# Batches of 112 and 96 rows, piece loads over four groups, and the plane copy on ScalarE, in a graph network of three layers

**Trace summary.** The page is one execution under the profiler, slowest core; times in us unless marked ns, Lnnn a source line. Parts: engine busy times, 40 slices in busy tenths (PEclk is TensorE's granted clock), DMA queues, the critical chain, the costliest instruction groups (busy, mean ns, idle before and its releaser), DMA issues.

```text
span 6458.6 us, 73312 instructions
## 1 busy us (share of the span) xinstructions
PE 3000.9 (46%) x8058; PEld 1656.1 (26%) x8058; DVE 3995.7 (62%) x5440; ACT 350.3 (5%) x542; POOL 4582.0 (71%) x4701
## 2 busy tenths in 40 slices
PE   5555555423333345544444444444644444444444
PEld 4222222211121123322222222222322222222222
DVE  5888887755555556555555555555665555555555
ACT  1000000000000000000000000000000000000001
POOL 7777777765454465777777777777777777777776
PEclk6666666655555566665566566656666666666566
DMA  5233332222122221222222222222222222222221
GB/s 141 53 76 74 75 76 66 55 55 45 50 50 48 52 61 43 48 48 48 47 50 47 47 49 47 47 47 48 49 47 50 48 48 47 47 48 47 47 50 35
DMA packets 518884, 347.93 MB, mean 54 GB/s; under 512 B 247275, under 2 KB 410445, under 8 KB 517909
## 3 DMA queue, kind: packets, MB, share of 16 engines
q0 software_dynamic: 150080, 154.46, 12.6%
q1 hardware_dynamic: 292752, 155.24, 9.4%
q10 hardware_dynamic: 75536, 33.46, 2.1%
HBM read 304.24 MB, written 38.36 MB: 53 GB/s over the span
## 4 chain that ended last, share of the span: by engine, by line
POOL 46%; issue 19%; SPq 18%; DVE 8%; DMA 6%; PE 3%; DVEq 0%; ACT 0%; ACTq 0%; POOLq 0%
POOL p_src L1068 46%; SPq L626 8%; DMA pool_sb<-in_edge_f 3%; SPq L622 2%; SPq L854 2%; SPq L809 1%; DVE pool_sb L1844 1%; DMA state<-state 1%; DVE work_ps L1945 1%; DVE folds L1980 1%; SPq L877 1%; DMA p_src<-p_tab 1%; SPq L868 1%; DVE p_src L1942 1%; SPq L813 1%
## 5 line engine op out<-in xcount | busy, mean ns | idle before, releaser
L1068 POOL DMA_INDIRECT p_src<-p_tab,idx_all x4603 | 4488.9, 975 | 1766.6 <-issue 1399.4
L1942 DVE TENSOR_TENSOR p_src<-work_ps,p_src 128x512 f32<-128x512 f32 x602 | 415.7, 691 | 1723.7 <-DMA p_src<-p_tab,idx_all 1415.6
L1238 PE MATMUL bank<-hot,folds 128*128 128x96 f32 x2408 | 621.0, 405 | 1619.4 <-DVE folds L1980 1613.6
L1219 PE MATMUL work_ps<-w_edges,msg 128*128 128x512 f32 x1204 | 1057.3, 977 | 25.7 <-DMA windows_sb<-q_tab 25.7
L1238 PEld LDWEIGHTS bank<-hot,folds 128*128 128x128 f32 x2408 | 500.0, 288 | 1889.3 <-DVE folds L1980 1830.5
L1975 DVE SCALAR_TENSOR_TENSOR work_ps<-work_ps,rel 128x1024 f32<-128x1024 f32 x602 | 741.5, 1232 | 20.8
L1945 DVE TENSOR_TENSOR work_ps<-p_src,bank 128x1024 f32<-128x1024 f32 x602 | 739.8, 1229 | 20.5
L1980 DVE TENSOR_REDUCE folds<-work_ps 128x256 f32<-128x1024 f32 x602 | 730.2, 1213 | 0.0
L1232 PE MATMUL bank<-hot,enc_w 128*16 128x96 f32 x832 | 150.8, 326 | 1058.8 <-DVE folds L1980 1058.8
L1294 PE MATMUL bank<-state,gate_w 128*128 128x468 f32 x324 | 254.2, 882 | 639.7 <-DVE chunk_sum L2000 336.2
L1844 DVE COPY_PREDICATED pool_sb<-dst_i,pool_sb 100x1095 f32<-100x1095 uint8 (+21 forms) x264 | 303.9, 1151 | 196.9 <-DMA pool_sb<-in_edge_f 185.1
(11 more groups left out here) (227 smaller groups left out, 2222.0 us busy)
## 6 DMA issues: line engine op xcount, KB each, us to landing
p_src<-p_tab ACTq DMA_DIRECT2D x9408, 0.2 KB
p_src<-p_tab SPq DMA_DIRECT2D x9408, 0.2 KB
p_src<-p_tab,idx_all POOLq DMA_INDIRECT x4666, 3.9
msg<-pack_edges SPq DMA_DIRECT2D x98, 256.0 KB
pick<-pack_rel_tab SPq DMA_DIRECT2D x196, 96.0 KB
msg<-in_edge_k SPq DMA_DIRECT2D x52, 256.0 KB
pick<-rel_tab SPq DMA_DIRECT2D x104, 96.0 KB
windows_sb<-q_tab ACTq DMA_DIRECT2D x304, 24.0 KB
```

The source lines that it names most:

```text
L1068: pool.indirect_dma_start(out=p_src[r][0:rows, t, :], out_offset=None, in_=p_tab[l][0:NODES, :], in_offset=bass.IndirectOffsetOnAxis(ap=id ...
L1219: nc.tensor.matmul(edge_ps[k % 2], attrs[n % 2][:, s, :], w1_edges[:, l, :], start=True, stop=True)
L1238: last = nc.tensor.matmul(fold_ps, folds[:, b, :], hot_all[n % 2][:, s * BLOCKS + b, 1:WINDOW + 1], start=(b == 0), stop=(b == BLOCKS - 1))
L1942: nc.vector.tensor_tensor(rows, edge_ps[k % 2], rows, ALU.add).then_inc(with_edge, 1)
```

**Starting point.**

- median of 3 runs: 6450.19 us (6450.04 to 6456.7)
- profiled execution, time: 6460.33 us
- profiled execution, span: 6458.6 us
- GpSimd busy: 4582.0 us (71%)
- VectorE busy: 3995.7 us (62%)
- TensorE busy: 3000.9 us (46%)
- ScalarE busy: 350.3 us (5%)
- chain that ended last: GpSimd 46%, issue 19%, SyncE's queue 18%, VectorE 8%, DMA 6%

**Computes.**

```python
h = x @ enc_W + enc_b
for l in range(3):
    cat = concatenate([h[src], h[dst], edge_attr_16], -1)          # [212500, 144]
    m = relu(cat @ msg_W1[l] + msg_b1[l]) @ msg_W2[l] + msg_b2[l]
    agg = segment_sum(m, dst, 12500)
    h = gru_cell(agg, h, gru_Wih[l], gru_Whh[l], gru_bih[l], gru_bhh[l])
out = layernorm(x + relu(h @ ro_W1 + ro_b1) @ ro_W2 + ro_b2)
```

**Modification.** The batches become 112 and 96 rows, 208 in all, and the scratch tensors are as long; the rows past the last unit hold padding. The last copy of each plane goes from VectorE to ScalarE, with a semaphore `turns`. The four loads of a piece (25 steps' indices and destinations), until now issued in one group, are issued one in each of four groups, starting four groups (before: two) ahead of the step in which their masks are made, which moves back by 12 steps (the last piece: 16). The checks at the start also cover the odd last unit.

```diff
-BATCHES = ((0, 100), (100, PACKS - 100))
+WHOLE_LEAST = len(MOST) + 1
+BATCHES = ((0, 112), (112, 96))
+PACK_ROWS = sum(count for _, count in BATCHES)
...
-PREP_OPS = (33, 34)
-PLANE_OPS = SHIFTS + 1
+PREP_OPS = (33, 33)
+PLANE_OPS = SHIFTS
...
         def piece_made_at(q):
-            return (0, PIECE_PACKS * (q + 1) + 20) if q < PIECES_ALL - 1 else (1, 20)
+            return (0, PIECE_PACKS * (q + 1) + 32) if q < PIECES_ALL - 1 else (1, 36)
...
-            return l, m // GROUP - 2
+            return l, m // GROUP - 2 * BLOCKS
...
             def pack_store(batch, at):
...
-                sp.wait_ge(press, pressed_by(FIRST_JOB + batch * BATCH_GROUPS + at))
+                sp.wait_ge(turns, nth_plane(batch, at) + 1)
...
             def pack_load(batch, at):
...
                     sp.wait_ge(press, pressed_by(FIRST_JOB + batch * BATCH_GROUPS + at - 2))
+                    if at - 2 >= PREP_GROUPS or at == 0:
+                        sp.wait_ge(turns, nth_turn(batch, at - 2) + 1)
...
-            def piece_load(q):
+            def piece_load(q, part):
...
-                for b in range(BLOCKS):
-                    half = slice(b * RUN, (b + 1) * RUN)
+                b = part % BLOCKS
+                half, here = slice(b * RUN, (b + 1) * RUN), slice(b * RUN * 128, (b + 1) * RUN * 128)
+                if part < BLOCKS:
                     sp.dma_start(idx_all[:, first:end, half].bitcast(I32), ...
+                else:
                     sp.dma_start(pieces_i[q % 2][:, 0:end - first, half], ...
...
                         for q in range(PIECES_ALL):
-                            if piece_loaded_at(q) == (l, g):
-                                piece_load(q)
+                            at_l, at_g = piece_loaded_at(q)
+                            if l == at_l and 0 <= g - at_g < 2 * BLOCKS:
+                                piece_load(q, g - at_g)
...
+            def turn_plane(group):
+
+                batch, at = job(group)
+                if batch is None or at < PREP_GROUPS:
+                    return
+                count, n = BATCHES[batch][1], nth_plane(batch, at)
+                s = at % 2 ^ 1
+                act.wait_ge(press, pressed_by(group))
+                act.wait_ge(packed, 16 * n)
+                if at == PREP_GROUPS:
+                    nc.scalar.copy(turned[0:count, 0:BLOCKS * 128],
+                                   plane_i[s][0:count, 0:STEP].rearrange("p (c g) -> p c g", g=RUN)[:, :, 0]).then_inc(turns, 1)
+                else:
+                    what, home = (plane[s], turned) if at > PREP_GROUPS + 1 else (plane_i[s], turned_i)
+                    nc.scalar.copy(home[0:count].rearrange("p (b g r) -> p b g r", b=BLOCKS, g=RUN),
+                                   what[0:count, 0:STEP].rearrange("p (b r g) -> p b g r", b=BLOCKS, g=RUN)).then_inc(turns, 1)
...
+                        if l == 0 and m % GROUP == GROUP - 1:
+                            turn_plane(m // GROUP)
                         for c, j in chunk_stages(l, m):
                             fast_chunk(l, c, j)
...
-                else:
-                    dve.wait_ge(packed, 16 * n)
-                    if at == PREP_GROUPS:
-                        squeeze(nc.vector.tensor_copy(turned[0:count, 0:BLOCKS * 128], ...))
-                    else:
-                        home = turned if at > PREP_GROUPS + 1 else turned_i
-                        squeeze(nc.vector.tensor_copy(home[0:count].rearrange("p (b g r) -> p b g r", b=BLOCKS, g=RUN), ...))
```

More of the change, by code:

```diff
@@ L93 @@
 PACK_SLACK = 40.0
-PACK_LAST = EDGES - (PACKS - 1) * PACK
 PACK_WIDE = PACK + 16
@@ L137, in build @@
         rel_tab = nc.dram_tensor("rel_tab", [BLOCKS, STEPS * 128], F32).ap()
[L138 to L142, removed]
+        pack_rel = nc.dram_tensor("pack_rel", [PACK_ROWS, STEP], I32).ap()
+        pack_src = nc.dram_tensor("pack_src", [PACK_ROWS, STEP], I32).ap()
+        pack_src_t = nc.dram_tensor("pack_src_t", [PACK_ROWS, STEP], I32).ap()
+        pack_rel_tab = nc.dram_tensor("pack_rel_tab", [BLOCKS, PACK_ROWS * 128], F32).ap()
+        pack_edges = nc.dram_tensor("pack_edges", [PACK_ROWS, 128, 128], F32).ap()
         ident = sb("ident", [128, 128], BF16)
@@ L296, in build @@
         pair_rise = pool_sb[0:PAIRED + 1, STEP:STEP + PACK].bitcast(BF16)
-        measured = run_counts[0:PAIRED, 0:2 * (len(MOST) + len(LEAST))].rearrange("p (j i) -> p j i", j=2)
+        measured = run_counts[0:PAIRED + 1, 0:2 * (len(MOST) + len(LEAST))].rearrange("p (j i) -> p j i", j=2)
         pair_flags = sb("pair_flags", [128, 5])
@@ L435, in build @@
         packed_whole = sem("packed_whole")
+        turns = sem("turns")
         pack_idx_in = sem("pack_idx_in")
@@ L580, in nth_plane, with nth_turn @@
             return batch * (BATCH_GROUPS - PREP_GROUPS) + at - PREP_GROUPS
+        def nth_turn(batch, at):
+            return nth_plane(batch, at) if at >= 0 else nth_plane(batch - 1, at + BATCH_GROUPS)
         def nth_load(batch, at):
@@ L855, in pack_load @@
                                  io["edge_f"][f:f + 1, edges].rearrange("o (u e) -> (o u) e", e=PACK)).then_inc(plane_in[at % 2 ^ 1], 16)
-            def piece_load(q):
+            def piece_load(q, part):
                 first, end = packs_of(q)
[L860 to L863, removed]
-                for b in range(BLOCKS):
-                    half = slice(b * RUN, (b + 1) * RUN)
+                if part == 0:
+                    sp.wait_ge(packed_whole, 16 * (2 if end <= BATCHES[0][1] else 4))
+                    sp.wait_ge(joined, end)
+                    if q >= 2:
+                        sp.wait_ge(remasked, q - 1)
+                b = part % BLOCKS
+                half, here = slice(b * RUN, (b + 1) * RUN), slice(b * RUN * 128, (b + 1) * RUN * 128)
+                if part < BLOCKS:
                     sp.dma_start(idx_all[:, first:end, half].bitcast(I32),
-                                 pack_src[first:end, b * RUN * 128:(b + 1) * RUN * 128].rearrange("u (r g) -> r u g", g=RUN)).then_inc(pack_idx_in, 16)
+                                 pack_src[first:end, here].rearrange("u (r g) -> r u g", g=RUN)).then_inc(pack_idx_in, 16)
+                else:
                     sp.dma_start(pieces_i[q % 2][:, 0:end - first, half],
-                                 pack_rel[first:end, b * RUN * 128:(b + 1) * RUN * 128].rearrange("u (r g) -> r u g", g=RUN)).then_inc(piece_in[q % 2], 16)
+                                 pack_rel[first:end, here].rearrange("u (r g) -> r u g", g=RUN)).then_inc(piece_in[q % 2], 16)
             def group_windows(l, n, g):
@@ L1615, in _ @@
                     spot = j * PACK + at
-                    last = nc.vector.tensor_tensor(measured[:, j, i:i + 1], pair_dst[0:PAIRED, spot:spot + 1], pair_dst[0:PAIRED, j * PACK:j * PACK + 1], ALU.subtract)
+                    last = nc.vector.tensor_tensor(measured[:, j, i:i + 1], pair_dst[:, spot:spot + 1], pair_dst[:, j * PACK:j * PACK + 1], ALU.subtract)
             measured_by(last)
@@ L1620, in _ @@
             measured_by(last)
-            measured_by(nc.vector.tensor_reduce(pair_flags[0:PAIRED, 4:5], measured.rearrange("p j i -> p (j i)"), AX.X, ALU.add))
+            measured_by(nc.vector.tensor_scalar(near[:], row_f[:], PAIRED - 0.5, None, ALU.is_lt))
+            whole_pairs = near[0:PAIRED + 1, :]
+            nc.vector.tensor_tensor(measured[:, 1, :], measured[:, 1, :], whole_pairs.to_broadcast([PAIRED + 1, len(MOST) + len(LEAST)]), ALU.mult)
+            measured_by(nc.vector.tensor_tensor(measured[:, 0, WHOLE_LEAST:WHOLE_LEAST + 1], measured[:, 0, WHOLE_LEAST:WHOLE_LEAST + 1], whole_pairs, ALU.mult))
+            measured_by(nc.vector.tensor_reduce(pair_flags[0:PAIRED + 1, 4:5], measured.rearrange("p j i -> p (j i)"), AX.X, ALU.add))
             measured_by(nc.vector.tensor_scalar(far[:], row_f[:], 2.0 * PACK_RATE, -PACK_SLACK, ALU.mult, ALU.add))
             for j in range(2):
-                last = nc.vector.tensor_tensor(measured[:, j, 0:1], pair_dst[0:PAIRED, j * PACK:j * PACK + 1], far[0:PAIRED, :], ALU.subtract)
+                last = nc.vector.tensor_tensor(measured[:, j, 0:1], pair_dst[:, j * PACK:j * PACK + 1], far[0:PAIRED + 1, :], ALU.subtract)
             measured_by(last)
@@ L1631, in _ @@
             for j in range(2):
-                measured_by(nc.vector.tensor_tensor(apart[0:PAIRED], apart[0:PAIRED], measured[:, j, 0:1], ALU.add))
+                measured_by(nc.vector.tensor_tensor(apart[0:PAIRED + 1], apart[0:PAIRED + 1], measured[:, j, 0:1], ALU.add))
             measured_by(nc.vector.tensor_tensor(apart[0:1], apart[0:1], measured[0:1, 0, 1:2], ALU.add))
@@ L1851, in prepare @@
                     dve.wait_ge(plane_in[1], 16 * (nth_load(batch, 0) + 1))
+                    if batch:
+                        dve.wait_ge(turns, nth_plane(batch, PREP_GROUPS))
                     squeeze(nc.vector.tensor_copy(pack_base[0:count], dst[:, 0:1]))
@@ L1861, in prepare @@
```

(18 more changed lines are left out.)

**Outcome.** Run time went down by 6.0%.

The kernel after takes 6064.36 us (median of 4 runs, 6061.17 to 6066.49) against 6453.0 us before (4 runs): the ratio is 0.9397, interval 0.9381 to 0.9413, a gain of 389 us. The forecast was 6134 us with 6090 to 6185. The direction and the place were right; the gain is 73 us more than was forecast.

A forecast was written before the change was run, and what follows sets the result against it. The prediction took GpSimd's chain of row gathers in layer 0 to set the pace, slowed in the second batch by 97-row plane transfers. Sum: 6450 - 298 - 14 - 5 + 1 (extra checks) = 6134 us, range 6090 to 6185.

The forecast's parts named there:

- the load for which VectorE waits: Second batch of layer 0: the load of a 97-row plane holds the chain for 40.56 us.
- SyncE's slow issue: Second batch of layer 0: issuing the next plane load costs SyncE 15.73 us on the chain.
- the slow stretch: Layer 0 while the second batch is squeezed, about 1269 to 2345 us; 522 gathers in 1000 us of it.
- the rest, 298 us: Second batch: 522 gathers at the first batch's pace take 702 us in place of 1000, 298 us less.
- 14 us for the edges: The slow stretch reaches somewhat past the 1000 us window; its edges give some 14 us more.
- the forecast's two terms: Gains in the slow stretch: 298 us from gathers at the first batch's pace, some 14 us from the edges.
- The pace itself: The second batch should run at the first one's pace, 1.345 us a gather in place of 1.916.
- 5 us for cheaper gathers: Plane copy off VectorE: a less busy VectorE may make GpSimd's gathers a little cheaper, some 5 us.
- relieves SyncE only where its issues are slow: Splitting piece loads helps SyncE only at slow issues, which go anyway; no term in the sum.
- The feared harm: ScalarE's single rows 2 us late in 36 planes, 96-row planes still slow: about 6520 us; chance of slower 0.03.
- multiples of 16: Plane transfers: 97 rows seem spread over few DMA engines, 100 over many; 112 and 96 should be too.

**Why the gain was forecast in the right place and 73 us too small.**

**What made the kernel faster.** The forecast was 6134 us; measured were 6064. Changing the batches to 112 and 96 rows, with nothing else, took the kernel from 6452 to 6088 us, 364 of the 389 us. The cause of these is the 97 rows of the second batch before: the kernel after with one padding row more, 97 in place of 96, took 6532 in place of 6064 us. With 95 rows it took 6070, with 94 rows 6206 us. The row count sets over how many DMA engines a transfer is spread. The loads of a feature plane move one packet of 4,320 bytes for each row, and the traces have the time of each packet:

| rows of the load | packets under way at once, mean (most) | from the first packet to the end of the last |
|---|---|---|
| 97 (before, second batch) | 0.9 (2) | 18.0 us |
| 94 | 1.8 (4) | 10.2 us |
| 95 | 3.9 (7) | 5.4 us |
| 100 (before, first batch) | 4.8 (12) | 4.2 us |
| 96 (after, second batch) | 8.2 (20) | 2.5 us |

The Trainium skill, DMA: Bandwidth & Descriptors, section "Why a DMA increments its semaphore by 16 and not by 1", says that a copy from SyncE's or ScalarE's queue runs on the largest number of engines up to 16 that divides its slowest dimension: one for 97, two for 94, five for 95, ten for 100, sixteen for 96 and 112. No trace here names the engine of a packet, but the table has the same order, and so have the costs of the second batch against 96 rows: 468 us with 97 rows, 142 with 94, 6 with 95.

**How a transfer on one engine costs time.** The forecast had both effects, the load for which VectorE waits (40.56 us on the chain) and SyncE's slow issue (15.73 us), and took them for two things. They are partly one: the 40.56 us run from the start of the load's issue, which took 17.9 us behind the store of the plane before; its packets took 18.2. Experiments showed that neither direction is the whole: with 97 rows in the stores alone 6285 us, in the loads alone 6236 us, against 6532 with both and 6064 with neither. With 97-row stores, the issue of a plane load takes 17.2 us even where that load moves 112 rows; with 112-row stores it takes 0.44 us, but then the message inputs behind the 97-row load take 16.3 us. And SyncE has everything else of the group behind it: inputs, windows and 64 single-row copies. Small unrelated copies are late as well: in 700 us TensorE waited 161.3 us for 1.8 KB copies of counts, 19.6 us with 96 rows. That these stand behind the plane on the same engine fits all of this, but wasn't shown by itself.

**The step that failed: the slow stretch was priced by 522 gathers.** The forecast took the slow stretch as 522 gathers in 1000 us, priced them at the first batch's 1.345 us (702 us) and called the rest, 298 us, the gain, with 14 us for the edges. But GpSimd runs ahead of the work by up to seven buffers, and while VectorE was slow it filled them. Gathers count what GpSimd has begun, not what the chain has finished. These are the releasing adds of the kernel before, one a step (stretch, busy, count):

```profile
450.00:1250.00 800.00, 95.84 (x78) 0.64 0.33 71
1300.00:2300.00 1000.00, 79.25 (x65) 0.59 0.22 49
```

65 steps at the first batch's 800 / 78 = 10.26 us are 667 us, and the gain in that stretch is 333 us. Over the wider stretch of 1200 to 2400 us the kernel before began 661 gathers but finished 82 steps, which at 31 gathers for four steps hold 82 x 7.75 = 636; the 25 too many, at 1.345 us, are 34 us of gain that the forecast counted as work done. They bought nothing, since GpSimd can't carry its lead over the turn to layer 1: there, from 2500 to 2640 us, it stood idle for 73 us, 44.1 us of them in one wait, against 41 us with a longest wait of 8.9 in the same place of the kernel after (2110 to 2250 us). The 14 us for the edges were small too: 76 us beyond the window, at the window's own saving of 29.8%, would be 23. By steps, the traces give 1097.4 us for steps 108 to 180 before and 741.4 after, a gain of 356 us where the forecast's two terms make 312, and 10 us more until step 192. The pace itself was right: 72 steps at 10.26 us are 739 us.

**The term that was too small: the copy.** The forecast gave 5 us for cheaper gathers when the plane copy leaves VectorE. With the copy put back the kernel after took 6084.8 us, 20 us more; with the piece loads together it is 6088.0 against 6062.5 us, 26 us. In the first batch, where GpSimd sets the pace, the gathers were 32 ns longer with the copy on VectorE (1050 against 1018 ns), though GpSimd waited for nothing. Those that ran beside the copy took 1217 ns, while the median gather beside neither it nor a predicated copy took 952. With the 97-row batch this gain was hidden; the copy moved alone made the kernel before 0.15% slower. The Trainium skill, SBUF — State Buffer, section "SBUF: two separate sides", says that while VectorE runs an operation in a two-port mode, which a float copy from SBUF to SBUF triggers, GpSimd is locked out of a port that it needs to write the descriptors of its DMAs. The longer gathers agree with that; whether this copy, which reads with a stride, ran in that mode isn't shown.

**What was right.** The second batch does run at the first one's pace (605 and 608 gathers in 800 us). Splitting the piece loads is worth nothing here, 6062.5 us without it and 6064.4 with it. The forecast said that it relieves SyncE only where its issues are slow; in fact it harms there. Made alone, with 97 rows in the second batch, it cost 97 us: in 11 of 15 groups a piece load sits between the plane load and the message inputs, whose issue then takes 14.8 to 18.4 us, against 4.4 to 7.0 in the other four. What exactly the issue waits for there isn't shown. The feared harm, ScalarE's single rows coming late, didn't appear: VectorE waited 38.6 us for single-row copies in 1000 us of the second batch before, and 28.6 us in 700 us after.

**The reason given was too narrow.** The forecast took 112 and 96 to be good as multiples of 16. 95 rows, which aren't, cost 6 us, no more than the noise. What counts is over how many engines a transfer is spread.

**What to carry to other kernels.**

Look at the factors of the row count of every large transfer. Of the counts tried here the prime 97 was by far the worst, and one row more or less was worth 7% of the time (6532 against 6064 us). A slow transfer isn't only its own landing; look at the issue times of whatever is issued after it on that queue, and at unrelated small transfers. To price the slow stretch of a pipeline with buffers, count what its last stage has finished in it, not what the engine at its head has begun, since a head that waits for buffers has filled them all and loses that lead again.

**What was not expected of the hardware.**

- Splitting work over time on a DMA queue with a backlog made it worse by 97 us (four loads once in about six groups, against one load in four of them).
- Predicated copies on VectorE, too, make GpSimd's gathers dearer. In the first batch of the kernel after the 151 gathers that ran beside one took 1175 ns on average, the other 453 took 966. With nearly all of their columns left out, the mean gather fell from 1018 to 975 ns in the first batch and from 1019 to 955 ns in the second, and 39 us were gained, in one run, with the same DMAs in flight. That is about what a kernel that squeezes in another way could gain.
- Two engines weren't enough for the planes (142 us at 94 rows); five were.
